# Deeper source gathers in the last round, and dense units moved from round 3 to round 0

### What does this kernel compute?

```python
x = layernorm(x + segment_mean(x[src] @ W0 + b0, dst))
m = relu(x[src]) + 1e-7                      # softmax per segment and feature
x = layernorm(x + (x + segment_sum(softmax_by_segment(m, dst) * m, dst)) @ W1 + b1)
x = layernorm(x + hop(hop(x)))               # hop: normalised sum over edges and the node itself
score = exp(clip(((x@Wk+bk)[src] * (x@Wq+bq)[dst] / sqrt(12) * (edge_attr@We+be)).sum_per_head(), -5, 5))
wV = segment_sum((x@Wv+bv)[src] * score, dst)
x = layernorm(x + wV / (segment_sum(score, dst) + 1e-6))   # 8 heads of 12
```

### What does the change do?

Dense units: a chunk of round 0 takes two instead of one (48 instead of 24 in the round), round 2 takes 84 instead of 86, and round 3 the rest, 61 instead of 83. The second unit of a chunk in round 0 is put at other places of the PE and ACT order than the first. Square buffers of the dense part (DSQ) go from two to three. In round 3 ACT scales the own rows of chunk n+1 after it has normalised chunk n-2, one dense unit is put ahead of the root of the row variances, VectorE does its dense work before it refines that root, and HOP3 has three buffers. In round 4 the sources have eight buffers: V and four halves of the dense input tiles DX. POOL gathers chunk n, then scatters chunk n-7; the carried sums are fetched after scatter 21 instead of after 22. The messages M4 lie in two of the dense output tiles DY.

```diff
@@ -54,7 +54,7 @@
 
 def tick_table():
     table, at = {}, 0
-    plan = [(0, [1] * (NCH - 1) + [0], 5), (1, [0] * NCH, 6), (2, spread(86, NCH - 2) + [0, 0], 6)]
+    plan = [(0, [2] * (NCH - 1) + [0], 5), (1, [0] * NCH, 6), (2, spread(84, NCH - 2) + [0, 0], 6)]
     left = TICKS - at_most(plan) - 6
     plan.append((3, spread(left, NCH - 2) + [0, 0], 6))
     for r, steps, end in plan:
@@ -237,11 +237,13 @@
         XT = [sb(f"XT{k}", [P, G * P]) for k in range(6)]
         DX = [sb(f"DX{k}", [P, DC, D]) for k in range(2)]
         DY = [sb(f"DY{k}", [P, DC, D]) for k in range(3)]
-        DSQ = [sb(f"DSQ{k}", [P, G, D]) for k in range(2)]
+
+        V4 = V + [t[:, k:k + C, :] for t in DX for k in (0, C)]
+        DSQ = [sb(f"DSQ{k}", [P, G, D]) for k in range(3)]
         DXT = [sb(f"DXT{k}", [D + 1, DC * P]) for k in range(2)]
         stdt = [sb(f"stdt{k}", [DC, P]) for k in range(2)]
 
-        space = sb("space", [P, 11072])
+        space = sb("space", [P, 10520])
         place = [0]
 
         def carve(rows, width, again=False):
@@ -265,12 +267,12 @@
         LZ, GZ, U2, U3, SQ1 = (carve(C, D) for _ in range(5))
 
         MO = [carve(C, D, again=k == 0) for k in range(2)]
-        HOP, HOP3 = ([carve(C, D) for k in range(2)] for _ in range(2))
+        HOP, HOP3 = [carve(C, D) for k in range(2)], [carve(C, D) for k in range(3)]
         SQ3 = carve(C, D)
 
         UB = [carve(C, D, again=k == 0) for k in range(2)]
         XB = [carve(C, D) for k in range(2)]
-        M4 = [carve(C, W4) for k in range(2)]
+        M4 = [t[:, :, :].rearrange("p t d -> p (t d)")[:, 0:C * W4].rearrange("p (t d) -> p t d", d=W4) for t in DY[0:2]]
         XA = [carve(C, D) for k in range(2)]
         QS = [carve(C, D) for k in range(2)]
         VS = [carve(C, D) for k in range(2)]
@@ -364,7 +366,8 @@
         q_made, ke_made, v_made = signal("q_made", r4="real"), signal("ke_made", r4="real"), signal("v_made", r4="real")
         q_copied, v_copied, ke_read = signal("q_copied", r4="real"), signal("v_copied", r4="real"), signal("ke_read", r4="real")
 
-        gv = Ring(sems("gv", 4), {r: real for r in ROUNDS})
+        gv = Ring(sems("gv", 4), {r: real for r in ROUNDS[:4]})
+        g4 = Ring(sems("g4", len(V4)), {4: real})
         gx = Ring(sems("gx", 4), {0: wide_of})
         xd = Ring(sems("xd", 4), {1: lambda n: 1, 2: lambda n: 1, 3: lambda n: 1, 4: lambda n: 1})
         xe = Ring(sems("xe", 3), {3: lambda n: 1, 4: lambda n: 1 + (first_col(4, n) < LASTP)})
@@ -388,6 +391,10 @@
         def landed(eng, ring, r, n):
             if (r, n) in ring.at:
                 eng.wait_ge(ring.sem(r, n), ring.value(r, n))
+
+        def dense_stored(eng):
+            for k in range(3):
+                eng.wait_ge(d_stored[k], 16 * len(range(k, ND, 3)))
 
         def by_rows(psum, m):
             return psum[:, 0:m * D].rearrange("p (m d) -> p m d", d=D)
@@ -565,8 +572,8 @@
             for n in range(NCH + 2):
                 if n:
                     sources(n + 1)
+                store_rows(0, n - 2)
                 store_plain24(n - 2)
-                store_rows(0, n - 2)
                 store_plain1(n)
                 store_sums(0, n - 1)
                 for i in TICK[0, n] if has(n) else ():
@@ -683,19 +690,27 @@
                         after(pool, relu, r, n - 4)
                     if r in (2, 3):
                         after(pool, run, r, n - 4)
-                    if r == 4 and has(n - 4):
-                        pool.wait_ge(turned, turns.no[4, n - 4, "v", len(groups(real(n - 4))) - 1] + 1)
-                    gather(V[gv.slot(r, n)], row_i, first_col(r, n), real(n), table[r], gv, r, n)
-                    if r == 4 and n == 3:
-                        for k in range(3):
-                            pool.wait_ge(d_stored[k], 16 * len(range(k, ND, 3)))
-                    if r == 4 and has(n - 3):
-                        scatter(n - 3)
-                if r == 4:
-                    scatter(LAST - 2)
-                ends(r)
-            scatter(LAST - 1)
-            scatter(LAST)
+                    if r < 4:
+                        gather(V[gv.slot(r, n)], row_i, first_col(r, n), real(n), table[r], gv, r, n)
+                        continue
+                    ahead = len(V4)
+                    if n == 4:
+                        pool.wait_ge(d_turned, UNITS)
+                        pool.wait_ge(d_arg, ND)
+                    if has(n - ahead):
+                        pool.wait_ge(turned, turns.no[4, n - ahead, "v", len(groups(real(n - ahead))) - 1] + 1)
+                    gather(V4[g4.slot(4, n)], row_i, first_col(4, n), real(n), table[4], g4, 4, n)
+                    if n == ahead - 1:
+                        dense_stored(pool)
+                    if has(n - ahead + 1):
+                        scatter(n - ahead + 1)
+                if r < 4:
+                    ends(r)
+            for n in range(LAST - len(V4) + 2, LAST - 2):
+                scatter(n)
+            ends(4)
+            for n in range(LAST - 2, NCH):
+                scatter(n)
 
         @block.tensor
         def _(pe):
@@ -825,19 +840,24 @@
             pe.wait_ge(rhsl_ready, 1)
             pe.wait_ge(wyz_ready, 16)
             for n in range(NCH):
-                ticks = list(TICK[0, n])
-                for i in ticks:
+                first, second = TICK[0, n][:1], TICK[0, n][1:]
+                for i in first:
                     dense_std(i)
                 look_up(n, 0)
                 look_up(n, 1)
+                for i in first:
+                    dense_times(i)
                 after(pe, x1_root, 0, n)
                 turn(VX[gv.slot(0, n)], 0, n, "x", D + 2)
-                for i in ticks:
+                for i in first:
                     dense_turn(i)
                 look_up(n, 2)
                 messages(n)
+                for i in second:
+                    dense_turn(i)
                 look_up(n, 3)
-                for i in ticks:
+                for i in second:
+                    dense_std(i)
                     dense_times(i)
             seam(0)
             dense(TICK[0, "end"])
@@ -878,8 +898,8 @@
             pe.wait_ge(d_sq, UNITS)
             for n in range(NCH):
                 parts = groups(real(n))
-                landed(pe, gv, 4, n)
-                turn(V[gv.slot(4, n)], 4, n, "v")
+                landed(pe, g4, 4, n)
+                turn(V4[g4.slot(4, n)], 4, n, "v")
                 landed(pe, xe, 4, n)
                 turn(XE[xe.slot(4, n)], 4, n, "e")
                 after(pe, xb, 4, n)
@@ -948,9 +968,9 @@
                     if at == 0 and d > 2:
                         act.wait_ge(d_stored[d % 3], 16 * (d // 3))
                     act.activation(DY[d % 3][:, at:at + m, :], y, ACT.Copy)
-                    if k > 1:
-                        act.wait_ge(d_red, k - 1)
-                    act.activation(DSQ[k % 2][:, 0:m, :], y, ACT.Square,
+                    if k > 2:
+                        act.wait_ge(d_red, k - 2)
+                    act.activation(DSQ[k % 3][:, 0:m, :], y, ACT.Square,
                                    scale=(1 + EPS / 2) * float(D) ** -0.5).then_inc(d_sq, 1)
 
             def dense_roots(i):
@@ -1002,7 +1022,7 @@
                     for j in range(wide_of(n)):
                         to, scale = OT[ring.slot(r, n)][:, j, :], by[:, lo + j:lo + j + 1]
                         if r in (1, 3):
-                            row = psX[b][j // G][:, j % G * D:(j % G + 1) * D] if r == 1 else HOP3[b][:, j, :]
+                            row = psX[b][j // G][:, j % G * D:(j % G + 1) * D] if r == 1 else HOP3[n % 3][:, j, :]
                             last = act.activation(to, row, ACT.Copy, scale=scale)
                         else:
                             last = act.activation(to, (U0 if r == 0 else UB)[b][:, j, :], ACT.Identity, scale=scale,
@@ -1050,18 +1070,23 @@
 
             for n in range(NCH + 2):
                 ticks = list(TICK[0, n]) if has(n) else []
-                for i in ticks:
+                first, second = ticks[:1], ticks[1:]
+                for i in first:
                     dense_products(i)
+                    dense_stds(i)
                 normalise(0, n - 2)
                 plain_rows24(n - 2)
                 if has(n):
                     plain_roots(n)
-                    for i in ticks:
-                        dense_stds(i)
+                    for i in first:
                         dense_turned(i)
                     evacuate(0, n, "x", real(n), D + 2)
+                    for i in second:
+                        dense_products(i)
                     plain_rows1(n)
                     evacuate_yz(n)
+                    for i in second:
+                        dense_turned(i)
                     after(act, arg, 0, n - 1)
                     me.wait()
                     me.send(act.activation(SQ[:, 0:real(n), :], YZ[n % 2][:, 0:real(n), 0:D], ACT.Square,
```

(27 more changed lines are left out.)

### Where does the old version spend its time?

How to read it: one execution, slowest core, us unless ns; L and a number is a source line. 1 busy time by engine, 2 the same in 40 slices (tenths; PEclk the granted TensorE clock), 3 DMA queues, 4 the chain that set the end, 5 groups by cost and what they waited for, 6 DMA issues and landing times.

```text
span 2089.4 us, 27429 instructions
## 1 busy us (share of the span) xinstructions
PE 1222.2 (58%) x6275; PEld 1078.0 (52%) x6275; DVE 1559.8 (75%) x5391; ACT 1384.7 (66%) x4089; POOL 1418.2 (68%) x1391
## 2 busy tenths in 40 slices
PE   2445545454476676777776656666228665656562
PEld 2434545444354554667676645555127654545552
DVE  6878778777588888688887678888627867677674
ACT  1677887877666666578888688888725554545552
POOL 6777777776377777277774676665052777777776
PEclk9877777777555555566756555555566677777776
DMA  3556656564545545388877566665432323323221
GB/s 113 163 188 202 207 168 220 164 219 139 189 140 175 164 161 175 125 266 288 293 256 274 181 234 242 232 236 207 161 99 79 101 91 96 101 86 101 83 64 35
DMA packets 129307, 351.10 MB, mean 168 GB/s; under 512 B 32344, under 2 KB 36279, under 8 KB 129146
## 3 DMA queue, kind: packets, MB, share of 16 engines
q1 hardware_dynamic: 84970, 283.30, 37.8%
q0 software_dynamic: 44176, 66.06, 13.2%
HBM read 167.79 MB, written 182.91 MB: 168 GB/s over the span
## 4 chain that ended last, share of the span: by engine, by line
POOL 35%; ACT 17%; DVE 15%; issue 15%; PE 11%; DMA 6%; SPq 1%; DVEq 0%; POOLq 0%; ACTq 0%
POOL V L629 20%; POOL out_dram L664 10%; POOL XD L629 5%; DVE AG L1422 3%; PE bank L775 3%; PE bank L730 3%; ACT OT L1006 2%; PE bank L723 2%; ACT DY L979 2%; ACT space L1040 2%; ACT space L1132 2%; DVE din_st L1367 2%; DMA XD<-table 2%; ACT DXT L940 1%; ACT OT L1008 1%
## 5 line engine op out<-in xcount | busy, mean ns | idle before, releaser
L629 POOL DMA_INDIRECT V<-table,row_i x784 | 816.8, 1042 | 335.5 <-issue 251.4
L775 PE MATMUL bank<-w1x,DXT 97*128 97x96 f32 x1564 | 330.1, 383 | 160.2 <-ACT DSQ L953 113.0
L775 PEld LDWEIGHTS bank<-w1x,DXT 97*128 97x128 f32 x1564 | 313.0, 296 | 180.1 <-issue 146.6
L723 PE MATMUL bank<-ident,V 128*98 128x128 f32 (+1 forms) x392 | 92.3, 413 | 361.5 <-ACT plain_guess L1023 188.5
L922 ACT ACTIVATE XT<-bank 96x512 f32<-96x512 f32 (+1 forms) x246 | 143.6, 591 | 218.0 <-PE bank L723 217.0
L664 POOL DMA_INDIRECT out_dram<-OT,out_i x197 | 208.9, 1060 | 101.0 <-issue 59.4
L723 PEld LDWEIGHTS bank<-ident,V 128*98 128x98 f32 (+1 forms) x392 | 70.0, 193 | 375.5 <-ACT plain_guess L1023 196.4
L629 POOL DMA_INDIRECT V<-in_x,src_i x196 | 192.6, 983 | 64.8 <-issue 59.1
L629 POOL DMA_INDIRECT XD<-in_x,xd_i x197 | 192.5, 977 | 60.0 <-issue 59.7
L745 PE MATMUL bank<-ident,DX 128*96 128x128 f32 x782 | 189.4, 391 | 0.0
L1422 DVE SCALAR_TENSOR_TENSOR AG<-AG,keep_fwd,space 128x96 f32<-128x96 f32 (+1 forms) x392 | 144.9, 370 | 14.9
(11 more groups left out here) (243 smaller groups left out, 3218.7 us busy)
## 6 DMA issues: line engine op xcount, KB each, us to landing
DX<-in_x SPq DMA_DIRECT2D x39, 960.0 KB, 6.8
out_dram<-DY SPq DMA_DIRECT2D x39, 960.0 KB, 5.5
table<-space SPq DMA_DIRECT2D x96, 384.0 KB, 2.7
table<-OT SPq DMA_DIRECT2D x96, 384.0 KB, 4.5
XD<-table SPq DMA_DIRECT2D x96, 384.0 KB
sums<-AG SPq DMA_DIRECT2D x72, 384.0 KB
sums<-AG SPq DMA_DIRECT2D x24, 768.0 KB
V<-table,row_i POOLq DMA_INDIRECT x784
```

The source lines that it names most:

```text
L629: pool.indirect_dma_start(out=to[:, j, :], out_offset=None, in_=of, in_offset=bass.IndirectOffsetOnAxis(ap=indices[:, at + j:at + j + 1], ...
L723: last = pe.transpose(psT[k % 2][0:rows, j * P:(j + 1) * P], of[:, at + j, :], ident[:, :])
L775: last = pe.matmul(y_bank(k)[:, j * D:(j + 1) * D], DXT[d % 2][:, c * P:(c + 1) * P], w1x[0:D + 1, :], start=True, stop=True)
```

### What were the times without the change?

| | |
|---|---|
| median of 3 runs | 2085.68 us (2085.56 to 2086.70) |
| profiled execution: time, span | 2091.19 us, 2089.4 us |
| busy: PE, DVE, ACT, POOL | 1222.2, 1559.8, 1384.7, 1418.2 us |
| mean granted TensorE clock | 0.67 |
| round's end gather of carried sums (HS), first and fourth round | at 530.1 and 1501.0 us |
| first gather of round 4 | at 1521.5 us |

### What was predicted before the run?

It saw no one bound: POOL's issue of indirect transfers sets rounds 0 and 4, ScalarE round 3. Terms 8 - 4 - 46 - 35 = -77 us gave 2009 us, 8 times in 10 between 1980 and 2045.

### Did it help?

The kernel now needs 5.5% more time.

The changed kernel takes 2201.74 us (median of 4, 2199.92 to 2203.56) where the old one takes 2086.19 us beside it: ratio 1.055, 95% interval 1.0532 to 1.0569. It is 115 us slower.

A forecast was written before the change was run, and what follows sets the result against it.

The forecast's parts named there:

- forecast plus 8 us: Round 0: taking 24 more dense units was to add 8 us, most of their ScalarE time hiding under saturated POOL.
- 2.7 us of slack: Round 0: VectorE's 30 us wait for gathered rows over some eleven chunks, taken as room per chunk for the second unit.
- forecast minus 46 us: Round 3: ScalarE sets the pace, so losing 22 dense units at 2.1 us each was to save 46 us.
- 2.1 us of ScalarE's busy time: Rounds 3 and 0: ScalarE cost of one dense unit, 1.64 us plus about 0.48 us for the copy beside the square.
- may save a little more: Round 3: the new order was said to perhaps save a little more, with no size given.
- forecast minus 35 us: Round 4: 32 more gathers in POOL's 40.3 us idle time take about 40 us off, less 5 us for computing.
- the 5 us taken off for computing: Round 4: allowance of 5 us because computing must keep some 18 us a chunk while late scatters come back to back.
- forecast minus 4 us: Round 2: losing two dense units was to save 4 us.
- The rival that was named: In-order queues wait in round 0, plus 100 us, and round 4 gives nothing: about 2095 us; slower had chance 0.04.

The follow-up runs named there:

- all three moves: Changed kernel with round 3's XE load one store earlier, round 0's last look-up before the second unit's transposes, VectorE's second unit behind scale and shift: 2029.48 us, ratio 0.9709.

### Why was the prediction wrong?

**The cause.** The prediction was 2009 us, a gain of 77 us, and the kernel took 2202 us, a loss of 115 us. The loss has two causes, both waits and neither an engine that had too much to do. In round 0 the second dense unit was laid into a closed ring of waits that already paced the chunk: plus 97 us. Taking it partly out, by two exchanges of order with the same work, gave back 72 of them. In round 3 the new order of ScalarE wants rows that SyncE asks for only then: with the load asked for one store earlier alone, the round lost 101 us and the kernel came from 2202 to 2098 us. With all three moves the kernel took 2029 us, 2.9% less than the old one and inside the range that had been given for the change itself.

**Round 0, forecast plus 8 us, measured plus 97 us. Wrong by 89 us, about as much as round 3.** The step was: POOL is saturated, VectorE waited 30 us for gathered rows in some eleven chunks, so a chunk has 2.7 us of slack and the added 2.1 us hides. The error was to add up busy time. ScalarE was busy 15.7 of 20 us, but the room was not room on the chain: part of a chunk's work lies in a ring that goes from ScalarE through TensorE and VectorE back to ScalarE, and its length is what decides. The chain of waits of the old kernel shows it, from one normalising of rows to the next: 19.1 to 20.2 us in five early chunks (19.84 from 128.82 to 148.66 us), 21.37 and 19.88 us in two late ones, in which the whole work of a unit runs, against POOL's 20.3 us a chunk. That is a slack of 1.2 us at best and of nothing late in the round, where 2.7 had been taken. After the change the ring took 24.75 us in the chunk shown and 25.0 in the mean from 241 to 616 us, 4.7 more than POOL's pace; the first rings, when the dense pipeline fills, took less (21.5 to 23.2 us), and the round grew by 97 us. The wait of VectorE for gathered rows was no measure of this slack. In the old kernel's chunk at 345 us VectorE began its statistics of the gathered rows at 348.76 us, after 3.52 us of such a wait, but ScalarE was normalising until 352.40 us and then used them without waiting: the rows were late for VectorE and not for the ring.

**That it was the order and not the load is shown three ways.** The engines were less busy after the change than before (VectorE 113 instead of 123 us in a window of 160 us). With the last look-up of a chunk ahead of the second unit's transposes the round lost 44 us. With VectorE's second unit behind the scale and shift that ScalarE waits for, it lost 28 us more, and in the same 160 us VectorE and ScalarE were now busy 134 us each. The ring went with them: 25.0, then 23.0, then 22.1 us a chunk. 25 us of the excess were left; by the chain they lie in ScalarE's dense work ahead of the normalising, which no run moved. The Trainium skill says (PSUM — Partial Sum Buffer, Engine vs sequencer instructions) that ScalarE's, VectorE's and GpSimd's queues are strict FIFO and that matmuls start and complete in program order. By that rule a look-up behind a waiting transpose waits too. The trace agrees: VectorE stood idle for 3.88 us before one such look-up (from 353.5 to 357.35 us), and the exchange on TensorE gave 1.8 us a chunk.

**Round 3, forecast minus 46 us, measured plus 42 us. Wrong in one term, which was left out.** The 22 units that left the round are worth even more than forecast: 54 us with the load of the second own rows (XE) early, 61.5 us with it late, 2.5 to 2.8 us each where 2.1 us of ScalarE's busy time had been counted. But the prediction put the new order down as something that "may save a little more", a term of nothing without a reason, and together with the unchanged list of loads it costs 101 us. ScalarE now scales the rows of chunk n+1 right behind normalising chunk n-2, and SyncE's list has the load of chunk n+1 behind the store that waits for that same normalising. The load was issued at 1426.92 us and ScalarE could go on at 1431.96 us, in every chunk anew; the wait was 134.7 us in all and fell to 29.0 us when the load came one store earlier. Two in-order lists have to be laid side by side to see this. The diff shows only ScalarE's; SyncE's list of this round was not changed. What the new order would be worth with its rows always there stays open: with the old number of units and the load one store earlier the round took 359.0 us, against 364.0 us before, one execution each, but ScalarE still waited 42.0 us for the load, against 7.7 before.

**Round 4, forecast minus 35 us, measured minus 30 us. Right.** POOL filled its idle 40 us with 32 more gathers and then went on without a gap until near the end. The kernels with this round 4 took 531.8 to 539.9 us for it against 567.9, so the gain is 28 to 36 us, and whether the 5 us taken off for computing should have been 10 is within this spread. What the forecast did not see is what bounds the round afterwards: issues of SyncE are about 70% of the chain of round 4, where in the old kernel POOL's transfers were 65%. TensorE waits 61.8 us for the edge attributes, where it had waited 173.0 us for gathered rows before. The timeline shows SyncE held for 13 to 18 us at a time while it issues behind such a load, and a chunk takes some 19.5 us (1892.95 to 1931.89 us for two), where the forecast had computing keep 18. The Trainium skill (DMA: Bandwidth & Descriptors, Why a DMA increments its semaphore by 16 and not by 1) says that a load over 127 partitions goes through one DMA engine where 128 go through 16. These loads cover 127 partitions (381.0 KB each, 3 KB a partition). No row here shows how many DMA engines carried them, and that they are the next limit of round 4 was read from the chain and the waits and not tried.

**Round 2, forecast minus 4 us, measured plus 1.5 us.** Not clear of the spread: with the same units the round took 285.3 to 289.0 us in the five kernels measured.

**The rival that was named came true by half.** It had the in-order queues waiting for each other in round 0 with plus 100 us, which is what happened, and a round 4 without gain, which did not. Its own sum was wrong: plus 100, minus 46 for round 3, minus 4 for round 2 and nothing for round 4 make plus 50, so 2136 us and not 2095. Slower was given 4 chances in 100, though the old kernel's own chain held the numbers, rings of 19.1 to 21.4 us against 20.3, that speak for it. The 101 us of the late load were in neither sum.

### What carries over to other kernels?

Before work is added to a pipeline with a saturated engine, find the ring in the chain of waits, from one instruction to the same one a chunk later, and compare its length with the saturated engine's pace: the difference is the slack, and busy shares are not. Take several rings, and some from chunks in which all of the added work is already running. Put added work behind the signal that the next engine waits for, not ahead of it. When one engine's order is changed, look up in the unchanged list of the transfers' issuer what each new position now waits for.

### What was not expected of the hardware?

In this kernel a load of 384 KB on whose landing ScalarE stood cost it 5 to 7 us when it was asked for at the moment of need, issue and the wait for other transfers included (5.30 and 6.67 us in front of L1160). An issue on SyncE behind the edge attributes was held for 17.87 us, while the DMA share was 0.32 (1676 to 1695 us).
